# A transformer block in one launch: a reordered front with other PSUM banks, and split down projections in the tail

**Trace summary.** How to read it: one execution, slowest core, us unless ns; L and a number is a source line. 1 busy time by engine, 2 the same in 40 slices (tenths; PEclk the granted TensorE clock), 3 DMA queues, 4 the chain that set the end, 5 groups by cost and what they waited for, 6 DMA issues and landing times. The chain is left out here.

```text
span 713.6 us, 13990 instructions
## 1 busy us (share of the span) xinstructions
PE 690.7 (97%) x4786; PEld 378.5 (53%) x4786; DVE 579.2 (81%) x882; ACT 600.0 (84%) x524; POOL 172.8 (24%) x143
## 2 busy tenths in 40 slices
PE   8988999999999999999999999999999999999997
PEld 7864445454554455454545455445545454544577
DVE  6977787988789678978798878967897879889885
ACT  5775888889888998889888988899888998899752
POOL 2322131411212211313141121221131314115221
PEclk9999999999999999999999999999999999999989
DMA  3000000000000000000000000000000000000001
GB/s 104 12 2 0 1 16 2 1 2 15 0 0 0 4 11 0 0 4 11 0 0 0 15 0 0 0 4 11 0 0 4 0 0 0 0 1 0 1 9 52
DMA packets 9526, 5.01 MB, mean 7 GB/s; under 512 B 672, under 2 KB 9376, under 8 KB 9504
## 3 DMA queue, kind: packets, MB, share of 16 engines
q1 hardware_dynamic: 8832, 4.20, 2.1%
q10 hardware_dynamic: 672, 0.52, 0.2%
HBM read 3.67 MB, written 1.05 MB: 7 GB/s over the span
## 5 line engine op out<-in xcount | busy, mean ns | idle before, releaser
L1122 DVE TENSOR_TENSOR psums<-psums,probs 128x1024 f32<-128x1024 f32 (+3 forms) x268 | 294.7, 1100 | 30.5 <-ACT probs L776 21.4
L755 ACT ACTIVATE clamped<-psum 128x2048 f32<-128x2048 f32 (+2 forms) x200 | 262.6, 1337 | 59.8 <-PE psum L522 56.4
L776 ACT ACTIVATE probs<-clamped 128x3072 f32<-128x3072 f32 (+3 forms) x136 | 256.0, 1917 | 11.0 <-ACT clamped L755 8.7
L544 PE MATMUL psum<-probs,V 128*64 128x512 f32 (+3 forms) x1280 | 251.7, 529 | 4.1 <-DVE V L1061 2.5
L522 PE MATMUL psum<-Qs,K 64*128 64x512 f32 (+3 forms) x1920 | 221.2, 373 | 0.0
L522 PEld LDWEIGHTS psum<-Qs,K 64*128 64x128 f32 x1920 | 161.7, 185 | 65.9 <-issue 35.4
L881 POOL TENSOR_TENSOR probs<-probs,causal 128x256 f32<-128x256 f32 (+1 forms) x96 | 104.7, 1116 | 300.9 <-ACT probs L776 300.9
L544 PEld LDWEIGHTS psum<-probs,V 128*64 128x64 f32 x1280 | 89.1, 137 | 157.4 <-issue 146.2
L888 POOL TENSOR_TENSOR psums<-psums,probs 128x1024 f32<-128x1024 f32 x16 | 38.2, 2385 | 166.2 <-DVE psums L1122 166.2
L441 PE MATMUL psum<-xaT,WT 128*64 128x512 f32 x256 | 68.7, 616 | 0.9 <-DVE xaT L1066 0.9
L1120 DVE COPY psums<-probs 128x1024 f32<-128x1024 f32 x31 | 38.9, 1254 | 11.3 <-POOL probs L881 11.1
(11 more groups left out here) (111 smaller groups left out, 432.7 us busy)
## 6 DMA issues: line engine op xcount, KB each, us to landing
X<-in_L_attn_x_dram SPq DMA_DIRECT2D x4, 256.0 KB, 5.2
out_dram<-X SPq DMA_DIRECT2D x4, 256.0 KB, 2.3
raw_qkv<-in_L_attn_Wq_dram SPq DMA_DIRECT2D x8, 64.0 KB, 1.8
raw_qkv<-in_L_attn_Wk_dram SPq DMA_DIRECT2D x8, 64.0 KB, 1.9
raw_qkv<-in_L_attn_Wv_dram SPq DMA_DIRECT2D x8, 64.0 KB, 1.9
raw_o<-in_L_attn_Wo_dram SPq DMA_DIRECT2D x8, 64.0 KB, 1.9
w_up_nat<-in_L_ffn_w_up_dram ACTq DMA_DIRECT2D x1, 256.0 KB, 3.9
w_dn_nat<-in_L_ffn_w_down_dram ACTq DMA_DIRECT2D x1, 256.0 KB, 4.7
```

Source lines behind the costliest of these rows:

```text
L544: last = pe.matmul(o, V[:, jt, DH * a:DH * (a + 1)], probs[:, u % PBUF, a, col:col + width], start=first, stop=last_one)
L755: act.activation(clamped[:, u % CBUF:u % CBUF + n, :, off:CH], banks[:, :, :, off:CH], ACT.Tanh, scale=SCALE / SOFTCLAMP).then_inc(clamp_d ...
L776: act.activation(probs[:, u % PBUF:u % PBUF + n, :, off:CH], clamped[:, u % CBUF:u % CBUF + n, :, off:CH], ACT.Exp, scale=SOFTCLAMP).then_ ...
L1122: dve.tensor_tensor(total, total, new, ALU.add).then_inc(summed, 1)
```

**Starting point.**

| what | value |
|---|---|
| median of 3 runs | 714.68 us (714.62 to 714.83) |
| the profiled execution | 715.3 us, its span 713.6 us |
| PE busy | 690.7 us, 97% |
| ACT busy | 600.0 us, 84% |
| DVE busy | 579.2 us, 81% |
| POOL busy | 172.8 us, 24% |

**Reference program.**

```python
x = x + 0.5 * ffn(layernorm(x), w_up, w_down)       # x: 1 x 2048 x 128
x = x + attn(layernorm(x), Wq, Wk, Wv, Wo)          # 16 heads of 64, causal
x = x + 0.5 * ffn(layernorm(x), w_up, w_down)
...
# attn: sim = 50 * tanh(q k^T * 64**-0.5 / 50), causal mask, softmax, times v, times Wo
# ffn: ternary_linear -> gelu -> ternary_linear, d_ff 512
# ternary_linear(x, w): x / (rms(x) + 1e-8) times the ternary w
#   (sign of w where |w| > 0.5 * mean |w|, else 0)
```

**Change tried.** In the front, the first eight side jobs use banks 6, 7, 6, 7, 6, 7, 5 and 4 instead of 6 and 7 by turns, with waits that fit. V 3 changes places with ss 1, and xa 2 goes between the first and second scores. ss 0 runs before the rounds, and V 2, xa 0, K 0, V 0 and WoT stand in other places. K 1's high part is copied by ScalarE instead of VectorE. ScalarE's squares of the last chunk are split around the copy of Q 3, and its empty activation before the first clamp is Exp instead of Tanh. VectorE's order is new: update 3 is split in two, and takes stand ahead of additions. In the tail, down(1, 1) runs in two halves around the turnings xt 1 and fin 0, down(1, 2) in two halves around xt 0, ss 2 before xt 0, and up(1, 3) after down(1, 2). VectorE's order follows, with update 2 ahead of the take of ss 0.

```diff
--- before.py
+++ after.py
@@ -94,11 +94,12 @@
         (-1, "WT", 0, 0), (-1, "ss", 3, 0), (-1, "ss", 2, 0), (-1, "xa", 3, 0), (-1, "K", 3, 0), (-1, "Q", 3, 0),
-        (-1, "ss", 1, 0), (-1, "V", 3, 0), (-1, "xa", 2, 0), (-1, "K", 2, 0), (0, "xa", 1, 0), (0.5, "K", 1, 0),
-        (1, "ss", 0, 0), (2, "V", 2, 0), (3, "xa", 0, 0), (3, "K", 0, 0), (4, "V", 1, 0), (5, "V", 0, 0),
-        (6, "Q", 2, 0), (7, "WoT", 0, 0), (8, "Q", 1, 0), (9, "Q", 0, 0),
+        (-1, "V", 3, 0), (-1, "ss", 1, 0), (-1, "xa", 2, 0), (-1, "K", 2, 0), (-1, "ss", 0, 0), (0, "xa", 1, 0),
+        (0.5, "K", 1, 0), (1, "V", 2, 0), (2, "xa", 0, 0), (2.5, "K", 0, 0), (4, "V", 1, 0), (4.5, "V", 0, 0),
+        (5, "WoT", 0, 0), (6, "Q", 2, 0), (8, "Q", 1, 0), (9, "Q", 0, 0),
     ]
-    LOW_BANK_JOBS, ONE_BANK = (0, 2, 4, 6), 8
+    FIRST_BANKS = (6, 7, 6, 7, 6, 7, 5, 4)
...
@@ -106,7 +107,7 @@
         (END, "den", 0, 0), (END, "out", 0, 0), (END, "xt", 1, 0), (END, "fin", 0, 0), (END, "ss", 3, 0),
-        (END, "xt", 0, 0), (END, "ss", 2, 0), (END, "ss", 1, 0), (END, "ss", 0, 0),
+        (END, "ss", 2, 0), (END, "xt", 0, 0), (END, "ss", 1, 0), (END, "ss", 0, 0),
     ]
...
@@ -115,7 +116,7 @@
-    SCALAR_HIGH = [i for i, e in enumerate(FIRST_JOBS) if e[1:3] in (("K", 3), ("Q", 3), ("K", 2), ("Q", 2), ("Q", 1))]
+    SCALAR_HIGH = [i for i, e in enumerate(FIRST_JOBS) if e[1:3] in (("K", 3), ("Q", 3), ("K", 2), ("K", 1), ("Q", 2), ("Q", 1))]
     BODY_HIGH = [i for i, e in enumerate(JOBS) if e[1] in "KQ"]
...
@@ -272,7 +273,7 @@
         def side(i, first=False):
-            return psum[:, 6 if first and i in LOW_BANK_JOBS else 7, :]
+            return psum[:, FIRST_BANKS[i] if first and i < len(FIRST_BANKS) else 7, :]
...
@@ -407,7 +408,7 @@
                     elif r == 3:
-                        pe.wait_ge(side_taken, LOW_BANK_JOBS[-1] + 1)
+                        pe.wait_ge(side_taken, first_count("K", 3))
                 elif r == 1:
...
@@ -428,7 +429,15 @@
                     pe.wait_ge(tern_stored, i_in + 1)
-                elif first and i_in < ONE_BANK:
+                elif first and entry[1:3] == ("V", 3):
+                    pe.wait_ge(xl_ready, CHUNKS)
+                elif first and entry[1:3] == ("ss", 1):
+                    pe.wait_ge(x_updated, 2)
+                elif first and entry[1:3] == ("xa", 2):
+                    pe.wait_ge(side_taken, first_count("Q", 3))
+                elif first and i_in < len(FIRST_BANKS) and FIRST_BANKS[i_in] == FIRST_BANKS[i_in - 2]:
                     pe.wait_ge(side_taken, i_in - 1)
...
@@ -511,6 +520,8 @@
                     pe.wait_ge(clamp_done, pair * UNITS + u + 1 - G)
+                if fresh and u == G - 1:
+                    pe.wait_ge(side_taken, first_count("ss", 1))
                 if u == first_unit[c]:
...
@@ -599,17 +610,18 @@
             first_job("Q", 3)
+            first_job("V", 3)
             first_job("ss", 1)
-            first_job("V", 3)
             down(0, 3, front)
-            first_job("xa", 2)
             pe.wait_ge(gelu_done, FT * CHUNKS)
             pe.wait_ge(y2_saved, 1)
-            pe.wait_ge(x_updated, 2)
-            for u in range(G):
-                score(0, u, fresh=True)
+            score(0, 0, fresh=True)
+            first_job("xa", 2)
+            score(0, 1, fresh=True)
+            score(0, 2, fresh=True)
             first_job("K", 2)
             down(0, 3, back)
+            first_job("ss", 0)
             for g in range(ROT):
...
@@ -625,16 +637,17 @@
             tail_job("out", 0)
+            down(1, 1, front)
             tail_job("xt", 1)
             tail_job("fin", 0)
+            down(1, 1, back)
             tail_job("ss", 3)
             up(1, 2)
-            down(1, 1)
-            tail_job("xt", 0)
             tail_job("ss", 2)
             down(1, 2, front)
+            tail_job("xt", 0)
+            down(1, 2, back)
             up(1, 3)
-            down(1, 2, back)
             tail_job("ss", 1)
...
@@ -660,9 +673,9 @@
-            def squares(k, r):
+            def squares(k, r, parts=range(FT)):
                 n = CHUNKS * k + r
-                for f in range(FT):
+                for f in parts:
                     act.wait_ge(gelu_done, FT * n + f + 1)
...
@@ -740,10 +753,11 @@
             first_high("K", 3)
+            squares(0, 3, (0,))
             first_high("Q", 3)
+            squares(0, 3, (1, 2, 3))
             normalise_xa(1)
-            act.activation(scrap[:, 2:3], ones[:, 0:1], ACT.Tanh)
-            squares(0, 3)
+            act.activation(scrap[:, 2:3], ones[:, 0:1], ACT.Exp)
...
@@ -800,7 +814,7 @@
                     for i, e in enumerate(jobs):
-                        if e[0] == 2 * g and e[1] in "KQ":
+                        if e[0] == (0.5 if first and g == 0 else 2 * g) and e[1] in "KQ":
                             high(i, jobs, base, pair + e[3], first)
...
@@ -906,9 +920,9 @@
                 root(kind, k, r)
+            root("rms", 0, 3)
             for u in range(G):
                 mask_unit(0, u)
-            root("rms", 0, 3)
             root("ln", 0, 3)
...
@@ -1013,6 +1027,9 @@
                 update(0, r)
+                update_statistics(r)
+            def update_statistics(r):
                 dve.wait_ge(x_updated, r + 1)
...
@@ -1177,28 +1194,38 @@
             first_take("Q", 3)
+            first_take("V", 3)
             first_take("ss", 1)
-            first_take("V", 3)
+            sum_squares(0, 3)
             first_take("xa", 2)
...
             first_take("K", 2)
+            normalise_xa(2)
+            first_take("ss", 0)
             dve.wait_ge(down_done, CHUNKS)
             dve.tensor_copy(y_kept[:, 1, :], Y(0, 3)).then_inc(y3_saved, 1)
-            normalise_xa(2)
             first_take("xa", 1)
-            sum_squares(0, 3)
+            update(0, 3)
             first_take("K", 1)
+            update_statistics(3)
+            first_take("V", 2)
             add_probs(0, 0)
-            first_take("ss", 0)
+            normalise_xa(3)
+            first_take("xa", 0)
             add_probs(0, 1)
-            update_first(3)
-            first_take("V", 2)
+            first_take("K", 0)
             add_probs(0, 2)
-            normalise_xa(3)
-            round_of(0, 1, FIRST_JOBS, 0, 0, 0, "B012", first=True)
-            round_of(0, 2, FIRST_JOBS, 0, 0, 0, "A01B2", first=True)
-            for g in range(3, ROT):
-                round_of(0, g, FIRST_JOBS, 0, 0, 0, "01A2B", first=True)
+            add_probs(0, 3)
+            add_probs(0, 4)
+            first_take("V", 1)
+            add_probs(0, 5)
+            first_take("V", 0)
+            add_probs(0, 6)
+            first_take("WoT", 0)
+            add_probs(0, 7)
+            add_probs(0, 8)
+            round_of(0, 3, FIRST_JOBS, 0, 0, 0, "A012", first=True)
+            round_of(0, 4, FIRST_JOBS, 0, 0, 0, "0A12B", first=True)
             with dve.Fori(0, PAIRS - 1) as p:
...
@@ -1216,18 +1243,18 @@
             last_take("fin", 0)
+            sum_squares(1, 1)
             last_take("ss", 3)
-            sum_squares(1, 1)
             normalise(1, 3)
+            last_take("ss", 2)
             update(1, 0)
+            update(1, 1)
             last_take("xt", 0)
-            last_take("ss", 2)
-            update(1, 1)
             sum_squares(1, 2)
...
             sum_squares(1, 3)
+            update(1, 2)
             last_take("ss", 0)
-            update(1, 2)
             update(1, 3)
```

**Estimate beforehand.** After its first rounds the kernel was taken as bound by TensorE, busy 97% of the span. 714.7 - 5.9 (waits) - 1.0 (clock) + 0 (tail) = 707.8, plus 0.7 for small waits: 708.5 us, range 706.0 to 711.8.

**After the run.** Faster: a run takes 0.67% less time than it did.

The kernel went from 714.75 us (714.62 to 714.87) to 709.85 us (709.65 to 710.01), medians: a ratio of 0.9933, 95% interval 0.9919 to 0.9948. The profiled execution after has a span of 707.8 us against 713.6 us: 5.8 us less, while the medians differ by 4.9 us.

What follows compares the result with a forecast made beforehand.

Steps and rivals of the forecast that it cites:

- the reserve: Whole kernel: 0.7 us added to the sum of 707.8 us for new small waits, giving 708.5 us.
- The front: late copies: Front, 30 to 80 us: TensorE waits 6.9 us for late copies and masks; about 1 us stays, 5.9 us go.
- ScalarE's wait for K 1: Front: ScalarE waits for K 1 between two clamps, about 1 us, which TensorE should not see.
- The front: the clock: Front, 60 to 65 us: granted clock 0.72 costs 1.4 us; 1 us comes back with the idle time gone.
- The tail: From out 0 on: low clock of 2.15 us set against VectorE's later chain; taken as 0, give or take 1 us.
- chain of VectorE: Tail: xt 1 turns some 1.6 us later, statistics to update 0 move with it, and down(1,2) will wait for update 0.

**Why the prediction was right, and where its sum was not.**

The forecast was 708.5 us within 706.0 to 711.8 us; the kernel took 709.85 us, 0.7% less than before. Its direction and its range held. The main cause of the gain is the one that it named: TensorE's idle time in the front fell from 6.9 to 0.7 us. That the sum came near is in part luck: the front gave 8.2 us where its terms, less the reserve, came to 6.2 us, the tail took 2.3 us more, and the two hid each other.

**The front: late copies (right, the main cause).** The prediction said that TensorE waits 6.9 us for copies and masks of VectorE and GpSimd between 30 and 80 us and that about 1 us of this would be left. Measured in the front stretch: idle time 6.91 us before and 0.68 us after, a gain of 6.2 us where 5.9 us was forecast. That this is the cause, and not the tail's new order, was shown by building each alone: the changed front with the old tail took 705.77 us (0.9873 of before, interval 0.9857 to 0.989), the old front with the changed tail 720.39 us (1.0066, interval 1.0046 to 1.0087). Of the 6.9 us, the trace before puts 4.6 us on late copies of VectorE (K 1, V 2, V 1 and the turned xa 0), 1.3 us on the first mask, and 1.0 us on ss 1, which waited for the copy of K 3 and waits no more in a bank of its own. That VectorE's order matters was shown by a run for one part: with the additions of units 0 to 6 put ahead of the takes again, one wait of TensorE, for the tokens that xa 0 turns, grew from 0.5 to 2.5 us and the front by 2.3 us. The early load of Exp's table, which might have moved all the rounds, is worth 0.4 us of the 8.2 us: with the load back in its old place the front grew from 71.2 to 71.6 us. What V 3's and ss 1's own banks, the early ss 0 and the first score ahead of xa 2 are worth one by one was not tried. ScalarE's wait for K 1, put at about 1 us that TensorE would not see, was 1.30 us of idle time on ScalarE; TensorE waited 0.2 us for the copy of K 1.

**The front: the clock (right in kind, too small).** The prediction gave 1.0 us back for the stretch at a granted clock of 0.72. The busy time of the same matmuls fell by 2.06 us. What was mis-sized is the term: it was read from one window of 5 us and rounded down, while the clock of the whole stretch of 43.11 us up to 78 us was 0.96, or 43.11 x 0.04 = 1.7 us. The low clock stood behind the idle times, and went with them. Its price is not fixed, though: the same old front, with the changed tail behind it, took 81.0 us instead of 79.4 us, at a clock of 0.90 instead of 0.95 from 35 to 70 us. And with the additions put ahead again the wait of 2.5 us in the front was followed by no low clock in it (1.00). The Trainium skill, page "TensorE: Matmul & The Clock Gate", section "What's actually happening", says in which direction it goes: the lower clock is the default, and activity of the engine releases it, with 1.2 and 2.4 GHz as the two levels. The traces agree: half a down projection stands at 1.95 us at a granted clock of 1.00 and, after a wait of 2.13 us, at 3.48 us at 0.56.

**The reserve for new small waits (not needed in the front).** 0.7 us was added to the sum for small waits; the front's waits came out at 0.7 us in all, already within the 1 us of waits that was counted as left over.

**The tail (the step that failed).** The prediction took the tail as 0, give or take 1 us: it set the low clock there, some 2 us, against a chain of VectorE that comes 1.6 us later. The tail lost 2.3 us (46.0 to 48.3 us from the last copy of O to the end). The chain was seen, and its size was right: the turning xt 1 and update 0 behind it come 1.5 and 1.4 us later, counted from the last copy of O, and down(1, 2) waits for update 0. Two things failed. The low clock did go from its old place (a matmul of up(1, 2) takes 0.39 us instead of 0.63 us), but it came back behind the new waits: TensorE waits 0.7 us before ss 2, 2.13 us before down(1, 2) and 1.61 us before ss 0, and halves of down then take 3.48 and 3.37 us instead of 1.95 us, at a granted clock of 0.56 and 0.57. And the waits cost more than the chain's shift: TensorE's idle time in the tail grew from 5.8 to 8.5 us. Small matmuls of no use, 8 and 6 of them, put into the waits before down(1, 2) and ss 0, brought both halves back to about 2.0 us and the tail to 45.6 us (707.27 us in all): 2.7 us of the changed tail are clock. With down(1, 1) put back whole behind the turnings the tail took 46.8 us (708.49 us in all): the half ahead of xt 1 is worth 1.5 us, of which 0.6 us are idle time.

**The old tail was no fixed price either.** The old tail behind the changed front took 42.7 us at full clock, against 46.0 us in the kernel before, where the same down(1, 1) took 4.90 us instead of 3.73 us. At full clock on both sides the changed tail thus costs 45.6 - 42.7 = 2.9 us; what was measured as 2.3 us is the difference of two tails that both lost some 3 us to the clock. The prediction did not look at what carries these 2.9 us by the traces. The change puts xt 0, the turning that the last up projection up(1, 3) reads, behind the wait for update 0, and the second half of down(1, 2) behind xt 0. So up(1, 3) starts 3.4 us later from the last copy of O, and the last sum of squares, which needs its gelu and squares, starts 2.8 us later. This is read from the traces; no run put xt 0 and up(1, 3) back alone. Why the clock held in one and fell in the other behind the same instructions is not shown.

**The sum.** Front -8.2, middle +0.2, tail +2.3, and a start that differs by 0.1 us make -5.8 us, which is the difference of the spans (713.6 to 707.8). The forecast was -5.9 - 1.0 + 0 + 0.7 = -6.2 us: near, because the front gave more and the tail took more than it said. The medians differ by only 4.9 us, since the profiled execution before was longer than its median and the one after shorter.

**What to carry to other kernels.**

When engines are in a fixed order, take first what another engine waits for (copies out of shared banks, the input of the next turning), and push bulk additions behind; where such a copy came 2.0 us later here, the bound engine waited 2.0 us longer. A half of work pulled ahead of a short operation fills a gap only if the chain that hangs on that operation has slack: follow that chain to the next wait and price that wait, and the low clock behind it, before calling it even. Look also for the work that starts the last chain through the other engines (here xt 0 and up(1, 3), with gelu and squares behind them), and see what the new order puts ahead of it. Compare variants by stretches between common events, since both the start and the clock move whole executions by one to three microseconds.

**What the runs showed of the hardware that was not expected.**

- Matmuls of no use paid in full where they were no longer than the waits of 2.13 and 1.61 us: 8 and 6 of them (2.03 and 1.50 us) gained 2.7 us in the tail; 16 and 12 (3.82 and 2.84 us) gained 0.6 us there and nothing in the median (710.0 us beside 709.85 us).
- VectorE's additions and GpSimd's masks took longer when they ran side by side. In the kernel before, the additions of squares ran beside the three masks, with these lines of its timeline:

```profile
51.70 3.56 POOL L881 TENSOR_TENSOR probs<-probs,causal 128x256 f32<-128x256 f32 x3 [3.75 <-ACT probs L776]
...
52.90 1.77 DVE L981 TENSOR_TENSOR probs<-probs 128x512 f32<-128x512 f32 x1
```

  In the changed kernel the additions of squares are done long before the masks, which run beside a copy and small operations only:

```profile
40.36 0.68 DVE L995 TENSOR_TENSOR probs<-probs 128x512 f32<-128x512 f32 x1
...
49.93 2.65 POOL L895 TENSOR_TENSOR probs<-probs,causal 128x256 f32<-128x256 f32 x3
```

  The same addition took 1.77 and 0.68 us, the same masks 3.56 and 2.65 us. The three additions of that chunk took 4.0 us before and 2.1 us after. In the kernel before they stood ahead of the copy of K 1, so this is likely a part of that late copy; no run tried it by itself.
- Changing ScalarE's table cost no more than the 1.28 us of the load: Exp started at once behind it (48.07 + 1.28, then 49.36). The Trainium skill, page "ScalarE: Activation LUTs", section "What ACT_TABLE_LOAD costs", adds about 1.38 us of drain to it. With the load in its old place the engine had been idle for 0.60 us before it, just as it was for 0.62 us before the same Exp without a load. In the changed kernel the early load stands right behind an activation that ends at 41.48 us:

```profile
41.50 1.28 ACT L760 ACT_TABLE_LOAD   x1
42.80 0.20 ACT L760 ACTIVATE scrap<-ones 128x1 f32<-128x1 f32 x1
```

  There too the switch takes 1.28 us and no drain is seen; the measurement decides for this case.
